# Three tiles instead of four left to the gathers of the first pass, and two changes of order

### What does this kernel compute?

```python
def _gcn_conv(x, W, b, src, dst, n):               # twice, with W1, b1 and W2, b2
    x = x @ W
    loops = jnp.arange(n, dtype=src.dtype)
    src_f, dst_f = jnp.concatenate([src, loops]), jnp.concatenate([dst, loops])
    deg = jax.ops.segment_sum(jnp.ones_like(dst_f, dtype=x.dtype), dst_f, num_segments=n)
    dinv = jnp.where(deg > 0, jax.lax.rsqrt(deg), 0.0)
    norm = dinv[src_f] * dinv[dst_f]
    return jax.ops.segment_sum(x[src_f] * norm[:, None], dst_f, num_segments=n) + b
...
C = 0.5 * (jnp.cos(edge_weight * (jnp.pi / CUTOFF_UPPER)) + 1.0)
C = C * (edge_weight < CUTOFF_UPPER).astype(x.dtype)
h = jax.nn.silu(edge_attr @ mlp_w1 + mlp_b1)
W = (h @ mlp_w2 + mlp_b2) * C[:, None]
msg = (x @ lin1_w)[src] * W
agg = segment_sum(msg, dst) / jnp.maximum(cnt, 1.0)[:, None]
out = jax.nn.silu(agg @ lin2_w + lin2_b) @ lin_w + lin_b
```

### Which lines change?

Three things change. Tiles 0, 6 and 12 are late, and no longer 0, 5, 10 and 15: there are 15 kept tiles for 14, so the first pass has one product and one stored tile more and seven slots (28 gathers) fewer (103 for 110); of the 18 builds one moves from the second pass into the first, and the second pass loads one tile more. In both passes VectorE makes the first selection of the following slot, and its edge fields, after the flush and the one-hots of the chunks, and no longer ahead of them. In the last stage `node_3` part 1 of a block runs three steps behind part 0 on TensorE and VectorE, and no longer two, ahead of the next block's first product, and the store follows a step later.

```diff
-LATE_TILES = (0, 5, 10, 15)
+LATE_TILES = (0, 6, 12)
...
@@ SyncE, last stage
-                    if h - 3 in PACKED_UPDATES:
-                        store_row(3, PACKED_UPDATES[h - 3])
+                    if h - 4 in PACKED_UPDATES:
+                        store_row(3, PACKED_UPDATES[h - 4])
                 for j in PACKED_TAIL[1:]:
                     load_x(3, j)
-                for h in range(PG, PG + 3):
-                    if h - 3 in PACKED_UPDATES:
-                        store_row(3, PACKED_UPDATES[h - 3])
+                for h in range(PG, PG + 4):
+                    if h - 4 in PACKED_UPDATES:
+                        store_row(3, PACKED_UPDATES[h - 4])
...
@@ VectorE, a slot of a pass
                         for q in plan.packs.get(n, [])[1:]:
                             pack_select(q)
-                        for q in following[0:1]:
-                            pack_select(q)
-                        for q in following:
-                            edge_fields(q)
                         for chunk in fresh[0:2]:
                             chunk_matrices(*chunk)
                         if n in plan.adds:
                             add_tile(c, plan.adds[n])
                         nodes_at(n)
+                        flush(c, n)
                         if c == 1 and n + 1 == SLOT_COUNT[c]:
                             window_onehot(2, 0)
-                        flush(c, n)
                         for chunk in fresh[2:]:
                             chunk_matrices(*chunk)
+                        for q in following[0:1]:
+                            pack_select(q)
+                        for q in following:
+                            edge_fields(q)
...
@@ VectorE, last stage
                     if h in PACKED_UPDATES:
                         node_3(PACKED_UPDATES[h], 0)
-                    if h - 2 in PACKED_UPDATES:
-                        node_3(PACKED_UPDATES[h - 2], 1)
+                    if h - 3 in PACKED_UPDATES:
+                        node_3(PACKED_UPDATES[h - 3], 1)
+                if PG - 3 in PACKED_UPDATES:
+                    node_3(PACKED_UPDATES[PG - 3], 1)
                 packed_flush(PG - 1)
...
```

### Where does the old version spend its time?

How to read it: one execution, slowest core, us unless ns; L and a number is a source line. 1 busy time by engine, 2 the same in 40 slices (tenths; PEclk the granted TensorE clock), 3 DMA queues, 4 the chain that set the end, 5 groups by cost and what they waited for, 6 DMA issues and landing times.

```text
span 1465.8 us, 36573 instructions
## 1 busy us (share of the span) xinstructions
PE 1259.5 (86%) x12470; PEld 1098.9 (75%) x12470; DVE 919.8 (63%) x3249; ACT 580.2 (40%) x1265; POOL 1026.0 (70%) x1039
## 2 busy tenths in 40 slices
PE   2357898898988988899689999999999498999996
PEld 2145887787887877788579999999999256766675
DVE  3987576677576777687526556646655635655575
ACT  2947565555556556566113413412310021211121
POOL 7667776675776667567477777777777567777773
PEclk9965999999999999999679999999999599889998
DMA  3246667566665665666778868878867624445432
GB/s 96 81 123 168 184 190 205 180 191 189 183 188 180 196 184 167 177 196 202 218 209 246 254 199 247 249 215 244 241 198 217 156 71 113 102 110 119 118 98 64
DMA packets 260338, 255.28 MB, mean 174 GB/s; under 512 B 136211, under 2 KB 217800, under 8 KB 259253
## 3 DMA queue, kind: packets, MB, share of 16 engines
q1 hardware_dynamic: 217269, 165.00, 38.8%
q0 software_dynamic: 42880, 87.88, 21.8%
HBM read 182.45 MB, written 70.31 MB: 172 GB/s over the span
## 4 chain that ended last, share of the span: by engine, by line
PE 59%; POOL 11%; DVE 9%; issue 8%; DMA 5%; ACT 4%; ACTq 2%; SPq 1%; DVEq 0%; POOLq 0%
PE ps_product L2118 28%; POOL ring_parts L1057 11%; PE ps_pack L2092 9%; PE ps_banks L2074 8%; PE ps_banks L2056 3%; ACT adjacency L1207 2%; DMA ring_parts<-node_table,packed_src 2%; PE ps_banks L2162 2%; ACTq L1237 1%; ACT packed_T L1243 1%; DMA src_raw<-in_src_dram 1%; PE ps_banks L2263 1%; PE ps_banks L2274 1%; DMA ring_parts<-node_table,src_idx 1%; DVE code_onehot L1598 1%
## 5 line engine op out<-in xcount | busy, mean ns | idle before, releaser
L2118 PE MATMUL ps_product<-adjacency,table_parts 128*128 128x232 bf16 x4704 | 534.0, 266 | 0.0
L1057 POOL DMA_INDIRECT ring_parts<-node_table_parts,src_idx x384 | 390.0, 1016 | 173.4 <-issue 118.3
L1057 POOL DMA_INDIRECT ring_parts<-node_table,src_idx x384 | 378.0, 984 | 150.9 <-issue 112.5
L2118 PEld LDWEIGHTS ps_product<-adjacency,table_parts 128*128 128x128 bf16 x4704 | 462.1, 99 | 9.4
L1207 ACT CAST adjacency<-ps_banks 128x550 f32 x504 | 336.9, 668 | 308.5 <-PE ps_banks L2074 258.2
L1057 POOL DMA_INDIRECT ring_parts<-node_table,packed_src x216 | 205.9, 953 | 80.1 <-issue 64.0
L2074 PE MATMUL ps_banks<-code_onehot,lo_onehot 128*128 128x400 bf16 (+2 forms) x1494 | 235.3, 268 | 27.3 <-ACT adjacency L1207 24.0
L2092 PE MATMUL ps_pack<-pack_onehot,edge_in 128*67 128x96 f32 x1664 | 182.1, 255 | 45.4 <-ACT packed_T L1243 36.4
L1598 DVE TENSOR_SCALAR code_onehot<-code_iota,code_T 128x600 bf16<-128x600 bf16 x504 | 179.4, 387 | 60.6 <-PE ps_banks L2074 58.6
L2074 PEld LDWEIGHTS ps_banks<-code_onehot,lo_onehot 128*128 128x128 bf16 x1494 | 152.5, 116 | 68.8 <-issue 29.0
L2092 PEld LDWEIGHTS ps_pack<-pack_onehot,edge_in 128*67 128x67 f32 x1664 | 155.3, 145 | 55.2 <-issue 52.3
(11 more groups left out here) (282 smaller groups left out, 1355.7 us busy)
## 6 DMA issues: line engine op xcount, KB each, us to landing
kept_tiles<-adjacency SPq DMA_DIRECT2D x98, 406.0 KB
adjacency<-kept_tiles SPq DMA_DIRECT2D x98, 406.0 KB
edge_in<-in_edge_attr_dram SPq DMA_DIRECT2D x207, 128.0 KB
packed_attr<-packed_T SPq DMA_DIRECT2D x8, 864.0 KB, 6.8
adjacency<-packed_attr SPq DMA_DIRECT2D x6, 1152.0 KB, 9.8
ring_parts<-node_table,src_idx POOLq DMA_INDIRECT x384
ring_parts<-node_table_parts,src_idx POOLq DMA_INDIRECT x384
node_table_parts<-table_parts SPq DMA_DIRECT2D x7, 672.0 KB, 3.7
```

The lines of the kernel that those rows point to most:

```text
L1057: gps.indirect_dma_start(to, None, rows, bass.IndirectOffsetOnAxis(index, 0)).then_inc(gathered[s], 16)
L2118: product = mm(ps_product[:, 0:COLS], table_parts[:, k, part, :], adjacency[:, buffer_of(c, tile), k, :], start=(k == 0 and part == 0), st ...
```

### How fast was the old version?

| what | value |
| --- | --- |
| time, median of 3 runs | 1467.26 us (1466.0 to 1468.26) |
| the profiled execution: its own time | 1467.54 us |
| the profiled execution: span in the trace | 1465.8 us |
| busy share PE, PEld, DVE, ACT, POOL | 86%, 75%, 63%, 40%, 70% |
| chain that ended last, by engine | PE 59%, POOL 11%, DVE 9%, issue 8%, DMA 5%, ACT 4% |
| first pass: first and last gather from the parts table | 155.9 and 718.1 us |
| last stage: first and last gather | 1175.9 and 1446.3 us |

### What happened to the run time?

Run time went up by 4.0%.

| | before | after |
| --- | --- | --- |
| time, median of 10 runs | 1467.74 us (1462.35 to 1471.78) | 1526.59 us (1520.53 to 1531.62) |
| ratio | | 1.0396, 95% interval 1.0373 to 1.0418 |
| profiled execution: own time, span | 1467.54, 1465.8 us | 1527.18, 1525.4 us |

The change made the kernel 59 us slower; the forecast was 9 us slower, with a range that ended at 1486 us.

A forecast was written before the change was run, and what follows sets the result against it. TensorE was taken to bound both passes, GpSimd the last stage. Passes 8 to 12 us longer, selections 1 us gained, a pair of adds (0.28 + 0.29 us) in the tail: 1476 us forecast, range 1463 to 1486.

The forecast's parts named there:

- the prediction's sum for both passes: First and second pass: one more product, seven window sums fewer and the moved build together add 8 to 12 us.
- the 28 gathers that go are not worth 35 us: First pass: TensorE busy 212 of 240 us, gathers occupy some 208, so removing 28 gathers does not gain 35 us.
- One more product costs 16.7 us: First pass, TensorE: one more product is 147 matmuls at 534.0 / 4704 us, a cost of 16.7 us.
- The build moves from one TensorE-bound pass to the other: Second pass to first: 28 of 504 chunks move, 13 us by TensorE's busy time, about zero net.
- A slot that goes takes its idle time with it: First pass, TensorE: seven window sums fewer save 4.5 us, or 8.6 us if each slot's whole 0.68 us idle goes.
- The selections' new place gives about 1 us: Both passes, VectorE's selections: ScalarE ended nearly all TensorE waits ahead of counting and packing, so only 1 us gain.
- The last stage runs at the pace of GpSimd: Last stage: GpSimd takes 182.9 + 57.3 us of 240 and waits only 1.2 us for TensorE.
- the later second product saves nothing and costs 0.6 us in the tail: Last stage: no saving from the later product; one more pair of adds (0.28 + 0.29 us) before the last flush.
- The strongest way to the other side: First pass held by the slot's round through GpSimd, VectorE and ScalarE: seven slots fewer outweigh the product, about 1458 us; faster 0.21.

### Why was the prediction wrong?

**The main cause.** One kept tile more makes the first pass 51 us longer, 613 for 562 us, and gives the second back only 6: with the three late tiles alone the kernel took 1512.2 us for 1467.0, so 45 of the 59 us, where the prediction's sum for both passes was 8 to 12 us. In the first pass TensorE is busy 29 us more, for the most part for the product and the counts of the tile, and idle 22 us more, because the chunks of 16 tiles, not 15, now pass in seven slots fewer and TensorE waits longer for ScalarE's copies: of their counts (28.3 for 20.5 us), and of packed edges (43.1 for 31.2 us), which ScalarE makes between and behind them. With the copies of counts cut from 11 columns to one in both kernels (0.67 to 0.38 us each) the distance between three and four late tiles fell from 45 to 26 us, and the added idle time in the first pass from 22 to 8 us. With the packed copies moved ahead in both kernels, the waits for them were nearly gone (4.5 and 6.9 us), and the added idle time, again 22 us, stood at the copies of counts alone (47.3 against 22.5 us).

**"The first pass is bound by TensorE, so the 28 gathers that go are not worth 35 us": right.** GpSimd only stood idle longer: its waits for TensorE in the first pass rose from 55 to 151 us, its busy share there fell from 69% to 59%.

**"One more product costs 16.7 us": nearly right.** 147 more matmuls in the first pass, with four late tiles, cost 13.5 us (1480.8 for 1467.35 us; by the 95% interval 6 to 16 us).

**"The build moves from one TensorE-bound pass to the other, 13 us, about zero net": not read, and wrong for the pass that it leaves.** Zero net was assumed. The three matmuls of a chunk's count take 0.45 us in the timeline between products, and the next matmul starts 0.29 us after them, so 28 chunks are 8 to 12.6 us of TensorE's time in the first pass. The second pass was relieved of the build (its counts took 38.3 us of TensorE before and 25.4 after) but gave 6 us in all, with one tile more loaded. It could give little more, because GpSimd holds that pass nearly as closely as TensorE does: its 328 gathers with their issue take 419 of 436 us after the change, 1.28 us each, and its waits for TensorE there fell from 15.0 to 4.7 us.

**"A slot that goes takes its idle time with it, 0.68 us each": wrong in sign, the largest miss.** This made a term of minus 4.5 to minus 8.6 us out of windows and their idle time. The idle time goes with ScalarE's copies for the tiles, not with the slots. Counting from the program, 40 slots of the first pass carry six chunks where 12 did. One slot per tile has counts and no products of an older tile between them; in the kernel with the tiles alone, TensorE's timeline of such a slot reads (start, us, engine, line, what, idle time ahead of it):

```profile
383.23 1.48 PE L2074 MATMUL ps_banks<-code_onehot,lo_onehot 128*128 128x400 bf16 x6 [1.45 <-ACT adjacency L1207]
385.00 0.71 PE L2074 MATMUL ps_banks<-code_onehot,lo_onehot 128*128 128x400 bf16 x3 [0.28 <-ACT adjacency L1207]
385.97 0.71 PE L2074 MATMUL ps_banks<-code_onehot,lo_onehot 128*128 128x400 bf16 x3 [0.26 <-DVE code_onehot L1598]
```

and ScalarE's timeline of the same slot:

```profile
384.05 0.80 ACT L1207 CAST adjacency<-ps_banks 128x550 f32 x1 [0.18 <-PE ps_banks L2074]
385.02 0.81 ACT L1207 CAST adjacency<-ps_banks 128x550 f32 x1 [0.16 <-ACT adjacency L1207]
385.99 0.62 ACT L1207 CAST adjacency<-ps_banks 128x550 f32 x1 [0.16 <-ACT adjacency L1207]
```

A chunk every 0.97 us, for a count of 0.45 us when TensorE runs warm between products. ScalarE copies almost without a pause and sets the pace here: by the program each count needs a bank that ScalarE must have copied. The granted clock falls too, to 0.50, the lower of its two levels (1.2 of 2.4 GHz), from 383 to 389 us, after 27 small matmuls and the wait of 1.45 us, so a count takes 0.71 us. Four chunks in such a slot cost four such rounds, six cost six. Of the 51 us, then, about 20 to 24 are the work that can be counted ahead (147 products, one started every 0.099 us, 14.6; 28 counts, 8.1 by their starts to 12.6 by their durations; less seven window sums of 0.35 to 0.51 us, 2.5 to 3.6), 22 the idle time, and some 5 to 9 us of longer busy time stay unexplained. Part of these may be the same waits: summed group by group, TensorE's busy time in the first pass grows by 17 us and not 29 (products 10.5, counts 10.2, window sums 3.3 less), so its matmuls overlap less in the records.

**"The selections' new place gives about 1 us": small, as forecast, but of the wrong sign.** Alone it cost 4 us (1471.2 for 1467.0 us, 95% interval of the ratio 1.0018 to 1.0062), and TensorE waited 0.7 us for a selection in its first pass. In the whole change, together with the denser tiles, it waits 6.0 us for them (0.8 us with the tiles alone), and the first pass takes 619 us, not 613. The waits of TensorE for ScalarE, by which the prediction set the selections aside, were themselves the prize: with ScalarE copying a slot's second pack in the order in which TensorE makes it, and nothing else changed, the kernel before fell to 1426.75 us. The Trainium skill, Perfetto Trace Analysis, section Per-instruction lifecycle, says that ScalarE takes its instructions strictly in order; the trace agrees: the wait for packed copies in the first pass, 31.2 us before, became 6.9 us when the copies changed places.

**"The last stage runs at the pace of GpSimd, the later second product saves nothing and costs 0.6 us in the tail": half right.** It saves nothing, but alone it cost 5 us: 4.5 us in the stage and 1.7 in the tail, in its trace. Two ways were overlooked. The product stands ahead of the sums of its step, and waits for VectorE's add of the block before (19.0 us for 3.5 us before; the sums' own wait for VectorE fell from 9.5 to 1.6 us). And the row of a block is done a step later, so its buffer comes free a step later, and the load of the x and scale rows of a later block starts right before VectorE needs them. After the whole change, the timeline of VectorE and then of the DMA queue's issues reads (L1726 ends a block's row, L1720 needs the next x and scale rows, L777 and L778 load them, L841 loads a piece of 1152 KB):

```profile
1339.94 0.29 DVE L1726 TENSOR_TENSOR row_out<-row_out,row_space 128x128 f32<-128x128 f32 x1
...
1342.41 1.28 DVE L1830 TENSOR_TENSOR acc<-acc,ps_banks 128x64 f32 x4 [0.80 <-PE ps_banks L2265]
1349.27 0.29 DVE L1720 TENSOR_TENSOR z_T<-acc,scale_in 128x128 f32<-128x128 f32 x1 [5.58 <-DMA scale_in<-inv_rows]
...
1337.21 1.25 SPq L841 DMA_DIRECT2D adjacency<-packed_attr  x1
1340.31 0.32 SPq L777 DMA_DIRECT2D row_space<-x_mid  x1
1340.67 0.99 SPq L778 DMA_DIRECT2D scale_in<-inv_rows  x1
```

The row is done at 1340.2 us, its load is issued at once and lands 8.6 us later, about when the piece does, which took 11.1 us from its issue at 1337.2; VectorE stands for 5.58 us. The chain that ended last, over the last stage and the tail after the change, had 10.8% of its time in this load:

```profile
by line: POOL ring_parts L1057 21.9%; DMA scale_in<-inv_rows 10.8%; issue 9.6%; PE ps_banks L2164 9.2%; PE ps_banks L2265 8.9%; PE ps_banks L2276 7.3%; DMA ring_parts<-node_table,packed_src 6.1%; PE ps_product L2257 5.1%; PE ps_pack L2257 3
```

With the second product alone VectorE waited only 1.8 us for it, after the whole change 9.1 us; the three parts alone add up to 45.2 + 4.2 + 5.4 = 54.8 us, and the 4 us that are missing to 59 may lie there and in the first pass's waits for selections. No two parts were tried together.

**"The strongest way to the other side, faster, at 1458 us, if the slot's round through the engines holds the pass": right in the premise, wrong in its sign.** The round through ScalarE does hold part of the pass, but it is walked once per chunk and per pack, and the change has more chunks and as many packs in fewer slots.

### What carries over to other kernels?

Before the idle time of a loop is credited to the turns that a change removes, ask what ends it: if it is a hand-over between two engines, count the hand-overs, not the turns. Work that moves between two stages is priced in each of them, and against the next engine's limit in the stage that it leaves. A result that comes a step later also frees its buffer a step later; look at what that buffer loads next.

### What was not expected of the hardware?

Taking away TensorE's work does not mirror adding it. 147 more products cost 13.5 us, but a tile with 139 products and most of its counts left out, some 20 to 25 us of matmuls, gave back 7 us, with the granted clock at 0.88 for 0.94 over that stretch; 12 products took 2.36 for 1.35 us in a part of it with a granted clock of 0.55, behind counts that had waited for ScalarE for 1.18 us and less. That the clock took back the rest was not tested by itself. The Trainium skill, TensorE: Matmul & The Clock Gate, section What's actually happening, has the array run at half of its 2.4 GHz after it has stood idle; the two durations come near that half, 1.75 times at a clock of 0.55, but the waits ahead of them were short.

The order of ScalarE's copies alone was worth 40 us (2.8%) in the kernel before, on an engine that is busy for 40% of the span.
